# Token normalisations on the scalar engine one block per slot, the quantised weight's transpose later

## The chip, the cores and the metric

The kernel runs on one core of a Trainium2 chip. The metric is the device time of one execution in microseconds (us); three timed executions of the kernel before gave 262.58, 263.46 and 263.66 us, median 263.46. Engines are named as in the profile: PE is TensorE, ACT is ScalarE, DVE is VectorE, POOL is GpSimd, SP is the engine whose queue issues most of the DMAs.

## The reference

The input x is 4 batches of 512 tokens of 128 numbers. With ln(t) = (t - mean) / sqrt(var + 1e-5) over the 128 numbers of a token:

```python
xn   = ln(x)                                     # plain, no gain
a    = ln(xn) * g1 + b1                          # a second normalisation
attn = window_attention(a)                       # 16 heads of 8, window 128, blocks of 128
ssm  = linear_attention(a)                       # elu + 1.0001, chunks of 128, running state
x1   = xn + (attn @ Wp_a + bp_a + ssm @ Wo_s + bo_s) @ Wo + bo
mlp  = gelu((ln(x1) * gm + bm) @ W1 + b1m) @ W2 + b2m
ffn  = fake_fp8(xn) @ fake_fp8(weight).T + bias  # one scale for each whole tensor, from its largest magnitude
out  = x + (x1 + mlp) + ffn
```

fake_fp8 scales by 448 / max|t|, rounds to fp8 e4m3 and scales back.

## The kernel before

A batch has 4 blocks of 128 tokens. The window attention of a batch is cut into 14 tiles (`TILES`: 2 for the first block, 4 for each of the other three), so there are 56 tiles, `NTILE = 56`. Every engine runs one loop over slots `s` from -7 to 57 and issues in each slot what belongs to it: the order on each engine is written out by hand, and the constants `..._AT` say in which slot a step stands. Engines meet by semaphores only. So an instruction whose semaphore isn't there yet holds up all that stands behind it on its engine.

In slot s PE issues `exp_scores(s)` (L450), `max_scores(s + 7)` while that tile exists (so up to slot 48), `window_out(s - 2)` (L490), in eight of a batch's slots `lin_scores` (L469) and, two slots later, `lin_out` (L505), and then steps for the next batch: the transposes of its tokens (`turn_tokens`, L357), four projections (L363), values (L369), keys (`turn_keys`, L377). ACT drains the scores: `exp_tile` (L1088) and `copy_lin` (L1095). DVE finds the row maxima (`top`, L1438), POOL masks (L934 to L948). Score tiles share two PSUM buffers `sc0` and `sc1` in turn; the small results (transposes, projections) share two buffers `misc0` and `misc1` in turn, so a step that opens one waits until the buffer of the last but one has been drained.

ACT also normalises tokens, in `norm` (its ACTIVATE is L1238): for batches 1 to 3 `x1_all = ln(ln(x))` (constant `XH_AT`), needed by `turn_tokens(b)` in slot 14(b-1), and for all four `xn_all = ln(x)` in place (`XN_AT`), needed by POOL's `residual(b)` in slot 6 for batch 0 and in slot 12, 26, 40 for the others. A call of `norm` is four ACTIVATEs, one for each block of 128 tokens, one behind the other at the end of the slot: x1 of batches 1, 2, 3 in slots -2, 12, 23, xn of batches 0 to 3 in slots 2, 11, 24, 37.

Near the end of the loop the tail is prepared. DVE finishes the inverse roots of the hidden normalisation in slots 49 and 51 (`ROOT_AT = 51`, L1313 to L1315), normalises batch 0 for the MLP (`norm_tokens(0)`, L1550, it signals `h_ready`), and in slot `QUANT_W_AT = 52` quantises the weight in five instructions (L1476 to L1481, it signals `wq_ready`). Between its slots 52 and 55 DVE has nothing else; in slot 55 it does `normalise(14)` (L1459, L1462) and then quantises the tokens of batch 0. PE issues `turn_quantised_weight` (L606) in slot 53, which waits for `wq_ready`, and behind it in the same slot `turn_hidden_in(0)` (L620), which waits for `h_ready`. In slot 54 follow `exp_scores(54)`, `window_out(52)`, `lin_scores`, `state_out` (L517) and `to_tokens(14)` (L526); in slot 55 `exp_scores(55)`, `window_out(53)`, `lin_out`, `to_columns(14)` (L533, it waits for DVE's `normalise(14)`) and the first MLP product `expand(0, 0)` (L628, it waits until ACT has copied the transposed batch 0, `columns_in(0)`, L1206); in slot 56 `window_out(54)`, `lin_out`, `turn_hidden_in(1)` and `expand(0, 1)`; in slot 57 `window_out(55)` and `turn_quantised(0)` (L612). Then comes the rest of the MLP and of the quantised product, for four batches, with the last unit's outputs between them, starting with `expand(1, 0)`.

Of the kernel before, what the change touches and what calls it, by code (L numbers as in the profile page):

```python
# [30 lines left out]
ACT = mybir.ActivationFunctionType  # L31
# [10 lines left out]
def attention_block_kernel(nc, x, g1, b1, Wqkv_a, bqkv_a, Wp_a, bp_a, Wqkv_s, bqkv_s, Wo_s, bo_s,  # L42
                           Wo, bo, gm, bm, W1, b1m, W2, b2m, ffn_w, ffn_b, out):
    B, L, D = x.shape
    N = L // C
# [23 lines left out]

    KT_AT, KV_AT = -6, -3  # L70
    LATE_COLS_AT, LATE_MIX_AT, LATE_B1_AT = 1, 3, 14
    XH_AT = {1: -2, 2: 12, 3: 23}
    XN_AT = {0: 2, 1: 11, 2: 24, 3: 37}
    RESIDUAL_0_AT = 6
    KEEP_AT = {-7: 2, -6: 2, -5: 3, -4: 3, -2: 3, -1: 3, 0: 2, 1: 2}

    AMAX_AT = (B - 1) * NT + 1
    QUANT_W_AT = NTILE - 4
    QUANT_AT = [NTILE - 1, NTILE, NTILE + 1]
    STATS_AT = [(B - 1) * NT, (B - 1) * NT + 5, (B - 2) * NT + MIX_AT + 1]  # L80
    ROOT_AT = NTILE - 5
    NORM_AT = [ROOT_AT + 1, NTILE - 1]
    EXPAND_AT = {NTILE - 1: (0, 0), NTILE: (0, 1)}
    RE = 4
    RL = 3
# [1 line left out]
    with ExitStack() as ctx:  # L87
# [232 lines left out]
        def _(pe):  # L320
# [372 lines left out]
            for s in range(-LEAD, END + 1):  # L693
                if 0 <= s < NTILE:
                    exp_scores(s)
                if s + LEAD < NTILE:
                    max_scores(s + LEAD)

                for b in range(B):
                    for m in range(N):  # L700
                        if s == b * NT + CT_AT[m] + 1:
                            turn_maxima(b * N + m)
                if 0 <= s - LAG < NTILE:
                    window_out(s - LAG)
                for b in range(B):
                    for t in range(NLIN):
                        if s == b * NT + LIN_AT[t] + LAG:
                            lin_out(b, t)
                for b in range(B):
                    for t in range(NLIN):  # L710
                        if s == b * NT + LIN_AT[t]:
                            lin_scores(b, t)
                if s == KT_AT:
                    turn_keys(0)
                if s == KV_AT:
                    key_values(0)
                if s == LATE_COLS_AT:
                    late_columns()
                if s == LATE_MIX_AT:
                    late_mix()  # L720
                if s == LATE_B1_AT:
                    late_b1()
                for b in range(B):
                    for m in range(1, N):
                        if s == b * NT + FIRST[m] + LAG:
                            state_out(b, m)
                for b in range(1, B):
                    prepare(b, s - (b - 1) * NT)
                for b in range(B):
                    for m in range(N):  # L730
                        if s == b * NT + NAT_AT[m]:
                            to_tokens(b * N + m)
                        if s == b * NT + OT_AT[m]:
                            to_columns(b * N + m)
                    if s == b * NT + MIX_AT:
                        mix(b)
                if s in KEEP_AT:
                    keep_going(KEEP_AT[s])
                if s == AMAX_AT + B:
                    turn_amax()  # L740
                if s == AMAX_AT + B + 2:
                    spread_amax()
                if s == QUANT_W_AT + 1:
                    turn_quantised_weight()
                if s == QUANT_AT[0] + 2:
                    turn_quantised(0)
                for b in range(2):
                    if s == NORM_AT[b] + 1:
                        turn_hidden_in(b)
                if s in EXPAND_AT:  # L750
                    pe.wait_ge(w1_ready, 1)
                    expand(*EXPAND_AT[s])
# [235 lines left out]
        def _(act):  # L988
# [230 lines left out]
            def norm_hidden(b):  # L1219
                act.wait_ge(h_root, 1)  # L1220
                if b >= 2:
                    wait_misc_full(act, ("hT", b - 2))
                for n in range(N):
                    t = b * N + n
                    ins = nc.scalar.activation(hn[b % 2][:, n, :], x1_all[:, b, n, :], ACT.Identity,
                                               bias=shift[:, 0, t:t + 1], scale=rs[:, 0, t:t + 1])
                ins.then_inc(h_ready, 1)

            def norm(dst, b, k):
                act.wait_ge(root_ready, 2 if b else 1)  # L1230
                if k == 0:
                    if b:
                        act.wait_ge(xh_ready, b)
                    else:
                        act.wait_ge(xh_chunk, N)
                for n in range(N):
                    t = b * N + n
                    ins = nc.scalar.activation(dst[:, b, n, :], xn_all[:, b, n, :], ACT.Identity,  # L1238
                                               bias=shift[:, k, t:t + 1], scale=rs[:, k, t:t + 1])
                return ins  # L1240

            for s in range(-LEAD, END + 1):
                for b in range(B):
                    for m in range(N):
                        if s == b * NT + DONE[m] + 1:
                            save_acc(b * N + m)
                        if s == b * NT + OT_AT[m] + 1:
                            save_columns(b * N + m)
                for b in range(1, B):
                    prepare(b, s - (b - 1) * NT)  # L1250
                if 0 <= s < NTILE:
                    exp_tile(s)
                for b in range(B):
                    for m in range(N):
                        if s == b * NT + CT_AT[m] + 1:
                            maxima_copied(b * N + m)
                late_copies(s)
                for b in range(B):
                    for t in range(NLIN):
                        if s == b * NT + LIN_AT[t]:  # L1260
                            copy_lin(b, t)
                for b in range(1, B):
                    prepare_rests(b, s - (b - 1) * NT)
                for b in range(B):
                    if b and s == XH_AT[b]:
                        norm(x1_all, b, 1).then_inc(xh_ready, 1)
                    if s == XN_AT[b]:
                        norm(xn_all, b, 0).then_inc(xn_ready, 1)
                if s == QUANT_W_AT + 2:
                    wait_misc_full(act, "wqT")  # L1270
                    nc.scalar.activation(wqT[:, :], misc_of("wqT")[:, 0:C // 2].bitcast(BF16), ACT.Copy)\
                        .then_inc(misc_free("wqT"), 1)
                if s == NORM_AT[1]:
                    norm_hidden(1)
                for b in range(2):
                    if s == NORM_AT[b] + 2:
                        columns_in(b)

            gelus(0, 0)
            save_acc(B * N - 1)  # L1280
# [403 lines left out]
```

## Time and profile before

| | us |
|---|---|
| timed executions | 262.58, 263.46, 263.66 |
| profiled execution, its own time | 266.1 |
| its span, first to last instruction | 264.3 |
| busy PE / DVE / ACT / POOL | 220.4 / 184.4 / 174.4 / 155.2 |

The profile is of one execution, and that one took 266.1 us, 2.6 us over the median of the timed ones; 1.8 us of it lie outside the span. No engine is busy all the time: the kernel is a mesh of waits, and the slots are read best by the starts of the 56 `exp_tile` instructions on ACT (39.2 us for slot 0, 221.6 us for slot 55), since each stands in a known slot.

### The profile page before, as it was taken

The page shows a single profiled execution, that of the slowest core. Times are in us where ns is not written, and L with a number is a line of the kernel's source. Part 1 is how long each engine was busy: PE and PEld are TensorE (multiplying, and loading weights), DVE is VectorE, ACT ScalarE, POOL GpSimd, SP SyncE. Part 2 cuts the span into 40 slices and gives each one's busy share as a digit, 9 for nine tenths or more (in the row PEclk, how much of TensorE's full clock was granted, in tenths as well). Part 3 has the DMA queues.
Part 4 walks back from the last instruction along what each step waited for, and adds up shares of the span by engine and source line. Part 5 has one row for each costly group of instructions (what it writes and reads, how often), then busy time and mean ns, then how long its engine had stood idle before and what let it go on. Part 6 is the DMA issues. An engine that isn't in the chain of part 4 may idle for free.

```text
span 264.3 us, 8423 instructions
## 1 busy us (share of the span) xinstructions
PE 220.4 (83%) x3241; PEld 149.6 (57%) x3241; DVE 184.4 (70%) x831; ACT 174.4 (66%) x300; POOL 155.2 (59%) x203
## 2 busy tenths in 40 slices
PE   4996767989697978997789799698788939899994
PEld 4653244655474645765565466476566625489754
DVE  7978994759756574798565478757896864959432
ACT  5675457886769767679777667867575827744530
POOL 8053206788876676568787755878755836112063
PEclk9996899999979999999999999799999988999999
DMA  5755733440551035004402510440000500001012
GB/s 143 185 158 142 199 86 92 120 125 4 151 137 41 15 106 141 2 21 114 115 15 74 133 43 4 122 125 5 4 5 0 163 5 2 1 0 42 0 42 79
DMA packets 26258, 19.56 MB, mean 74 GB/s; under 512 B 4453, under 2 KB 26090, under 8 KB 26218
## 3 DMA queue, kind: packets, MB, share of 16 engines
q1 hardware_dynamic: 24770, 18.88, 26.3%
q8 instruction: 26, 0.43, 0.7%
q10 hardware_dynamic: 1448, 0.14, 0.4%
q14 instruction: 14, 0.11, 0.2%
HBM read 3.42 MB, written 1.05 MB: 17 GB/s over the span
## 4 chain that ended last, share of the span: by engine, by line
PE 49%; DVE 23%; ACT 18%; issue 7%; DMA 1%; ACTq 1%; DVEq 0%
DVE masked_s L1438 8%; ACT pe_ring L1088 6%; PE acc L647 6%; PE acc L490 5%; PE sc L628 5%; PE sc L469 4%; PE misc L363 4%; PE sc L450 4%; PE acc L505 3%; PE sc L432 2%; PE misc L526 2%; PE acc L517 2%; ACT pl_ring L1095 2%; PE misc L549 2%; DVE rest L1362 1%
## 5 line engine op out<-in xcount | busy, mean ns | idle before, releaser
L1438 DVE CUSTOM_DVE_ANT_0 masked_s<-sc,mask_band 128x192 bf16<-128x192 f32 x192 | 56.9, 353 | 24.7 <-PE sc L432 24.4
L1088 ACT ACTIVATE pe_ring<-sc 128x1024 f32<-128x1024 f32 x56 | 57.5, 1027 | 18.9 <-PE sc L450 18.6
L940 POOL TENSOR_SCALAR_AFFINE_SELECT pe_ring<-pe_ring 128x512 f32<-128x512 f32 x48 | 30.7, 640 | 36.0 <-ACT pe_ring L1088 35.8
L1095 ACT ACTIVATE pl_ring<-sc 128x1024 f32<-128x1024 f32 x32 | 32.8, 1024 | 14.1 <-PE sc L469 14.1
L948 POOL TENSOR_SCALAR_AFFINE_SELECT pl_ring<-pl_ring 128x1024 f32<-128x1024 f32 x32 | 35.0, 1094 | 10.4 <-ACT pl_ring L1095 10.4
L490 PE MATMUL acc<-pe_ring,v 128*32 128x128 f32 x896 | 37.3, 286 | 0.0
L942 POOL TENSOR_SCALAR_AFFINE_SELECT pe_ring<-pe_ring 128x512 f32<-128x512 f32 x48 | 30.8, 641 | 0.0
L450 PE MATMUL sc<-stack 64*128 64x128 bf16 x448 | 22.9, 223 | 4.5 <-DVE maxc L1438 3.9
L490 PEld LDWEIGHTS acc<-pe_ring,v 128*32 128x32 f32 x896 | 21.7, 111 | 8.1 <-issue 1.0
L450 PEld LDWEIGHTS sc<-stack 64*128 64x128 bf16 x448 | 13.2, 96 | 18.9 <-issue 18.2
L432 PE MATMUL sc<-stack 64*64 64x192 bf16 x384 | 17.5, 258 | 4.7 <-DVE maxc L1438 3.5
L1438 DVE DVE_READ_ACCUMULATOR2_ANT maxc<- 128x1 f32 x256 | 21.2, 83 | 0.0
L505 PE MATMUL acc<-pl_ring,v 128*32 128x128 f32 x512 | 20.7, 281 | 0.0
L918 POOL TENSOR_TENSOR parts<-rest,parts 128x512 bf16<-128x512 f32 x16 | 19.9, 1241 | 1.3
L469 PE MATMUL sc<-stack 64*128 64x128 bf16 x256 | 12.9, 221 | 8.4 <-ACT pe_ring L1088 8.3
L916 POOL CAST parts<-rest 128x512 bf16<-128x512 f32 x16 | 10.2, 639 | 12.6 <-DVE rest L1352 8.1
L363 PE MATMUL misc<-xT,w_cols 128*128 128x512 f32 x32 | 16.9, 621 | 0.6 <-ACT stack L1023 0.5
L1459 DVE RECIPROCAL rden<-misc 128x32 f32<-128x32 f32 x16 | 5.7, 355 | 16.6 <-PE misc L526 16.2
L469 PEld LDWEIGHTS sc<-stack 64*128 64x128 bf16 x256 | 7.3, 95 | 16.1 <-ACT pe_ring L1088 13.8
L628 PE MATMUL sc<-stack,w 128*128 128x512 f32 x32 | 15.2, 603 | 1.3 <-ACT stack L1215 0.7
L505 PEld LDWEIGHTS acc<-pl_ring,v 128*32 128x32 f32 x512 | 15.3, 114 | 0.1
L1113 ACT ACTIVATE oT<-misc 128x256 f32<-128x256 f32 x16 | 6.1, 380 | 13.9 <-PE misc L533 13.9
(195 smaller groups left out, 465.6 us busy)
## 6 DMA issues: line engine op xcount, KB each, us to landing
stack<-parts SPq DMA_DIRECT2D x96, 128.0 KB, 2.5
stack<-zeros SPq DMA_DIRECT2D x11, 128.0 KB, 2.7
rest<-L_attn_x SPq DMA_DIRECT2D x4, 256.0 KB, 3.8
out<-phi_q SPq DMA_DIRECT2D x4, 256.0 KB, 2.3
xn_all<-L_attn_x SPq DMA_DIRECT2D x3, 256.0 KB, 4.6
w<-L_attn_W SPq DMA_DIRECT2D x2, 256.0 KB, 3.3
xn_all<-L_attn_x SPq DMA_DIRECT2D x4, 64.0 KB, 2.0
stack<-c_cols SPq DMA_DIRECT2D x16, 16.0 KB
```

Source lines behind the costliest of these rows:

```text
L363: nc.tensor.matmul(m[:, :], w_cols[:, i, :], xT[:, :], start=True, stop=True).then_inc(misc_full, 1)
L450: ins = nc.tensor.matmul(dst[:, s * 512 + o:s * 512 + o + C], k[s * ROWS:(s + 1) * ROWS, h, key * C:(key + 1) * C], q[s * ROWS:(s + 1) * R ...
L469: ins = nc.tensor.matmul(dst[:, o:o + C], k[s * ROWS:(s + 1) * ROWS, 4 * tau + j, n * C:(n + 1) * C], q[s * ROWS:(s + 1) * ROWS, 4 * tau + ...
L490: ins = nc.tensor.matmul(a[32 * ct:32 * ct + 32, u * C:(u + 1) * C], v[b % 2][:, key, 0, o:o + 32], p[:, src:src + C], start=first_in(U, c ...
L505: ins = nc.tensor.matmul(a[32 * j:32 * j + 32, 256 + u * C:256 + (u + 1) * C], v[b % 2][:, n, 1, o:o + 32], p[:, u * 512 + j * C:u * 512 + ...
L628: ins = nc.tensor.matmul(dst[:, j * 512:(j + 1) * 512], w1[:, k * P:(k + 1) * P], hT[b % 2], start=True, stop=True)
L940: pool.affine_select(out=prev, in_=prev, pattern=[[0, 4], [-1, C]], compare_op=ALU.is_gt, fill=0.0, base=0, channel_multiplier=1)
L942: pool.affine_select(out=cur, in_=cur, pattern=[[0, 4], [1, C]], compare_op=ALU.is_ge, fill=0.0, base=0, channel_multiplier=-1).then_inc(e ...
L948: pool.affine_select(out=p, in_=p, pattern=[[0, 8], [1, C]], compare_op=ALU.is_ge, fill=0.0, base=0, channel_multiplier=-1).then_inc(lin_m ...
L1088: nc.scalar.activation(dst, src, ACT.Exp).then_inc(sc_free(use), 1)
L1095: nc.scalar.activation(pl_ring[:, lt % RL, :], sc_of(use)[:, :], ACT.Copy).then_inc(sc_free(use), 1)
L1438: ins = nc.vector.tensor_tensor_reduce(out=masked_s[:, g % 2, o:o + w], in0=sc_of(use)[:, o:o + w], in1=mask, scale=1.0, scalar=2 * NEG, o ...
```

## The change

Each of the token normalisations gets a slot of its own for each block; the two constants hold four slots for each batch. The quantisation of the weight moves one slot on (DVE 52 to 53), its transpose on PE from slot 53 to 56 and its copy on ACT from 54 to 57. The transposes of batch 0's hidden tokens move from slot 53 to 54 on PE and their copy on ACT from 54 to 55; on ACT the copies `columns_in` now stand ahead of `norm_hidden(1)` in slot 55. The order in which the `misc` buffers are opened changes with it: before weight, hidden 0, nat 14, oT 14, hidden 1, quantised 0; after it nat 14, hidden 0, oT 14, weight, hidden 1, quantised 0.

```diff
-    XH_AT = {1: -2, 2: 12, 3: 23}
-    XN_AT = {0: 2, 1: 11, 2: 24, 3: 37}
+    XH_AT = {1: (-2, -2, -2, -2), 2: (10, 10, 11, 12), 3: (14, 15, 16, 17)}
+    XN_AT = {0: (0, 1, 3, 5), 1: (6, 7, 9, 9), 2: (17, 18, 19, 19), 3: (24, 25, 26, 28)}
...
-    QUANT_W_AT = NTILE - 4
+    QUANT_W_AT, TURN_W_AT = NTILE - 3, NTILE
...
-    NORM_AT = [ROOT_AT + 1, NTILE - 1]
+    NORM_AT = [NTILE - 3, NTILE - 1]
...
-                if s == QUANT_W_AT + 1:
+                if s == TURN_W_AT:
                     turn_quantised_weight()
...
-            def norm(dst, b, k):
-                act.wait_ge(root_ready, 2 if b else 1)
-                if k == 0:
+            def norm(dst, b, n, k):
+                if n == 0:
+                    act.wait_ge(root_ready, 2 if b else 1)
+                if n == 0 and k == 0:
...
-                for n in range(N):
-                    t = b * N + n
-                    ins = nc.scalar.activation(dst[:, b, n, :], xn_all[:, b, n, :], ACT.Identity,
-                                               bias=shift[:, k, t:t + 1], scale=rs[:, k, t:t + 1])
-                return ins
+                t = b * N + n
+                return nc.scalar.activation(dst[:, b, n, :], xn_all[:, b, n, :], ACT.Identity,
+                                            bias=shift[:, k, t:t + 1], scale=rs[:, k, t:t + 1])
...
-                    if b and s == XH_AT[b]:
-                        norm(x1_all, b, 1).then_inc(xh_ready, 1)
-                    if s == XN_AT[b]:
-                        norm(xn_all, b, 0).then_inc(xn_ready, 1)
-                if s == QUANT_W_AT + 2:
+                    for n in range(N):
+                        if b and s == XH_AT[b][n]:
+                            ins = norm(x1_all, b, n, 1)
+                            if n == N - 1:
+                                ins.then_inc(xh_ready, 1)
+                        if s == XN_AT[b][n]:
+                            ins = norm(xn_all, b, n, 0)
+                            if n == N - 1:
+                                ins.then_inc(xn_ready, 1)
+                if s == TURN_W_AT + 1:
                     wait_misc_full(act, "wqT")
...
-                if s == NORM_AT[1]:
-                    norm_hidden(1)
                 for b in range(2):
                     if s == NORM_AT[b] + 2:
                         columns_in(b)
+                if s == NORM_AT[1]:
+                    norm_hidden(1)
```

## Rows read from the trace of the kernel before

**Rows 1.** The page: the span, and busy time, share, instructions of PE.
```profile
span 264.3 us, 8423 instructions
...
PE 220.4 (83%) x3241; PEld 149.6 (57%) x3241; DVE 184.4 (70%) x831; ACT 174.4 (66%) x300; POOL 155.2 (59%) x203
```

**Rows 2.** Waits: who waited for whom, us in total, times, longest.
```profile
PE misc L606 <- DVE wq L1481: 4.7, 1, 4.7
```

**Rows 3.** PE's timeline, slots 53 to 57: start, us, instructions, idle before.
```profile
210.84 0.40 PE L469 MATMUL sc<-stack 64*128 64x128 bf16 x8
215.94 0.23 PE L606 MATMUL misc<-ident,wq 128*128 128x128 bf16 x1 [4.71 <-DVE wq L1481]
...
222.47 0.44 PE L533 MATMUL misc<-ident,nat 128*128 128x128 f32 x2
222.75 1.88 PE L628 MATMUL sc<-stack,w 128*128 128x512 f32 x4
...
229.59 1.95 PE L628 MATMUL sc<-stack,w 128*128 128x512 f32 x4 [0.74 <-ACT stack L1215]
```

**Rows 4.** DVE's timeline at the end of the loop and in the tail.
```profile
212.60 1.83 DVE L1550 TENSOR_SCALAR stack<-x_all,mv,rs 128x128 f32<-128x128 f32 x4
...
214.44 0.27 DVE L1476 TENSOR_SCALAR k_nat<-wf,fscale 128x128 f32<-128x128 f32 x1
...
215.59 0.29 DVE L1481 TENSOR_TENSOR wq<-k_nat,xT 128x128 bf16<-128x128 f32 x1
221.24 0.36 DVE L1459 RECIPROCAL rden<-misc 128x32 f32<-128x32 f32 x1 [5.35 <-PE misc L526]
221.63 0.42 DVE L1462 TENSOR_TENSOR nat<-misc,rden 128x256 f32<-128x256 f32 x1
...
246.58 1.11 DVE L1550 TENSOR_SCALAR stack<-x_all,mv,rs 128x128 f32<-128x128 f32 x4
```

**Rows 5.** POOL's timeline: its selects of slot 53.
```profile
211.91 0.64 POOL L942 TENSOR_SCALAR_AFFINE_SELECT pe_ring<-pe_ring 128x512 f32<-128x512 f32 x1
212.49 1.09 POOL L948 TENSOR_SCALAR_AFFINE_SELECT pl_ring<-pl_ring 128x1024 f32<-128x1024 f32 x1
```

**Rows 6.** ACT's timeline around slot 54.
```profile
212.46 0.48 ACT L1104 ACTIVATE acc_s<-acc,eps_col 128x256 f32<-128x256 f32 x1
217.69 1.02 ACT L1088 ACTIVATE pe_ring<-sc 128x1024 f32<-128x1024 f32 x1 [4.75 <-PE sc L450]
```

**Rows 7.** Windows: slots 11-13, 22-24, 25-27, 36-38; length, busy, clock.
```profile
76.11:86.41 10.30, 8.44 (x170) 6.29 (x174) 5.28 (x31) 8.86 (x17) 7.30 (x9) 1.00 0.26 71
113.81:125.76 11.95, 9.51 (x188) 6.65 (x188) 10.12 (x52) 10.66 (x21) 8.58 (x11) 1.00 0.31 80
125.76:134.24 8.48, 7.15 (x131) 5.39 (x134) 4.85 (x27) 6.09 (x9) 6.96 (x9) 1.00 0.30 80
160.99:173.05 12.06, 9.74 (x160) 6.64 (x163) 9.37 (x45) 9.29 (x17) 8.64 (x12) 0.86 0.30 80
```

**Rows 8.** ACT's timeline: normalisation blocks, and idle time that stands between them.
```profile
52.13 1.03 ACT L1088 ACTIVATE pe_ring<-sc 128x1024 f32<-128x1024 f32 x1 [0.77 <-PE sc L450]
...
78.70 1.64 ACT L1238 ACTIVATE xn_all<-xn_all,shift,rs 128x128 f32<-128x128 f32 x4
...
83.29 1.64 ACT L1238 ACTIVATE x_all<-xn_all,shift,rs 128x128 f32<-128x128 f32 x4
...
96.90 1.03 ACT L1088 ACTIVATE pe_ring<-sc 128x1024 f32<-128x1024 f32 x1 [0.63 <-PE sc L450]
99.75 0.38 ACT L1113 ACTIVATE oT<-misc 128x256 f32<-128x256 f32 x1 [1.82 <-PE misc L533]
...
129.32 1.02 ACT L1088 ACTIVATE pe_ring<-sc 128x1024 f32<-128x1024 f32 x1 [0.39 <-PE sc L450]
...
172.55 0.60 ACT L1069 ACTIVATE k_nat<-misc 128x512 f32<-128x512 f32 x1 [1.49 <-PE misc L377]
```

**Rows 9.** The chain of waits: start, us, what; slots 0 and 28.
```profile
42.00 0.59 ACT xT L1037
42.59 0.93 ACT pe_ring L1088
...
136.05 0.62 ACT pl_ring L1095
```

## The prediction

> **What bounds the kernel now.** I read the page first: in a span of 264.3 us PE is busy 83%, the others 59 to 70% [rows 1]. So no engine is a bound by itself, and what counts is which wait stands at the end of each chain. The second view is that of the waits. There one wait sticks out because it happens once: PE waits 4.7 us for the quantised weight, `wq` [rows 2]. The third view, PE's timeline, shows where. The last score tile of slot 53 starts at 210.84 and ends at 211.24; then PE has nothing until 215.94, when the weight's transpose starts [rows 3]. ACT has no scores for 4.75 us for the same reason [rows 6]. DVE's timeline shows why `wq` is late: DVE isn't idle, it works off a chain (inverse roots, four normalisations of batch 0 from 212.60, then the five steps of the weight from 214.44 to 215.88) [rows 4]. None of slot 54's score work needs that chain.
>
> The fourth view is windows by slot. The same 3 slots of two batches differ only by what stands in them. Slots 11 to 13 take 10.30 us, slots 25 to 27 take 8.48 [rows 7], and so do slots 39 to 41. The first hold two blocks of four normalisations (1.64 us each, at 78.70 and 83.29) [rows 8], the others none. So these two blocks cost 10.30 - 8.48 = 1.82 us now. Slots 22 to 24 (two blocks, 11.95), and slots 36 to 38 (one block, 12.06) [rows 7] take the same time: the blocks there lie in idle time, such as the 1.49 us for which ACT waits for the keys' transpose when no block is there [rows 8].
>
> **The tail part, step by step** (times of the profiled execution, as they would be if nothing earlier moved). PE leaves slot 53 at 211.24 and doesn't wait for `wq`.
> - Slot 54: the exponential's scores and `window_out(52)` need only what is there. The linear scores need the buffer that ACT empties just before `save_acc(14)`, whose second half starts at 212.46 and ends at 212.94 [rows 6]; the unit's transpose needs that too. ACT does exp 54 from 212.94, instead of 217.69: 4.75 us sooner.
> - The next thing late is `h_ready`, the end of DVE's four normalisations: 212.60 + 1.83 = 214.43 [rows 4]. `turn_hidden_in(0)` stands now behind slot 54's work, where before it was behind `wq`. PE arrives at about 213.9 and waits about 0.6 us. Behind it on PE is slot 55's exp tile.
> - DVE does the weight's five steps straight after, as before (nothing stands between DVE's slots 52 and 55), then `normalise(14)`. In the trace the steps take 215.88 - 214.44 = 1.44 us while POOL is idle: it ended its selects at 212.49 + 1.09 = 213.58 [rows 5] and got the next tile only after 218.7. Now POOL will be masking tile 54, slot 54's linear tile and tile 55 at just this time. The trace has no run of these steps under POOL. Bounds: nothing at one end. The nearest row is L1550, the same four instructions of 1.83 us beside POOL and 1.11 us without it [rows 4], a ratio of 1.65; 1.44 x 0.65 = 0.9 us. At the other end every one of the five steps waits for one whole select of 0.64 us [rows 5]: 3.2 us. I take 0.9. A gain I exclude, as the steps run without idle now.
> - `wq` is then ready at 214.44 + 1.44 + 0.9 = 216.8. `normalise(14)` takes from 221.24 to 222.05 = 0.81 [rows 4], so it ends at 217.6. PE has by then done slot 55's other work (about 216.5) and does `to_columns(14)` at 217.65 instead of 222.47. `expand(0,0)` came 0.28 later, 222.75 [rows 3]: now 217.95. It also needs the copy of the transposed batch 0 on ACT, behind exp 55; that ends near 217.1, so it isn't the last. The gain here is 222.75 - 217.95 = 4.8 us.
> - Slot 56 now holds the weight's transpose, 0.1 us of pitch. `wq` is a microsecond and more old then, and the copy of the weight on ACT fits ahead of that of batch 1. `turn_hidden_in(1)` opens its buffer after ACT's copy of unit 14's columns, which ACT does behind `norm_hidden(1)` near 219; PE comes for it near 220.8. The rest, down to `expand(1,0)` at 229.59 [rows 3] and to the end, is the same sequence behind the same predecessors, so it moves as a whole. Tail: 4.8 - 0.1 = **4.7 us** less; the bounds give 4.8 + 0.9 - 0.1 = 5.6 and 4.7 + 0.9 - 3.2 = 2.4.
>
> At the point between the two bounds a rule of the Trainium skill speaks. What the row shows: four equal instructions of DVE stretch by 65% beside POOL [rows 4]. By "SBUF — State Buffer", section "Who interferes with whom", DVE and GpSimd have a port pair that is locked for a whole instruction, and a DVE instruction with two SBUF inputs, or in a two-port mode, waits for a GpSimd one that reads SBUF until it ends. By that rule the upper bound of 3.2 us could be met here, since all five steps read SBUF and POOL's selects do too; the trace's 65% is far below one select for each instruction.
>
> **The spread part.** 24 ACTIVATEs move (the four of slot -2 stay); one costs 1.64 / 4 = 0.41 us of ACT [rows 8]. Between 24 x 0 and 24 x 0.41 = 9.8 us lies the whole price, so I go by slots.
> - Taken out: the blocks of slots 11 and 12. One single is left at the end of each, and the same places in slots 25 and 26 have 0.39 us of ACT idle before the next exponential (129.32 is one) [rows 8]. So slots 11 to 13 go to 8.48: **-1.8**. The blocks of slots 2, 23, 24 and 37: 0, as they lie in idle time (slot 3 ends with 0.77 us of idle before 52.13 [rows 8], and the chain of waits goes around slot 2's block). One small loss: slots 36 to 38 show a clock of 0.86 and take 12.06, slots 22 to 24 show 1.00 and take 11.95 [rows 7], and the latter will look like the former: **+0.1**.
> - Hidden where it goes: slots 3, 5, 6, 7, 9, 10 (ahead of ACT's waits for PE), 14 to 19 (0.63 us before 96.90 and 1.82 us before 99.75 are two of the waits there [rows 8]), 24, 25 and 26. In slots 9, 17 and 19 two stand together, 0.82 us, ahead of 1.1 us of idle or more. In slots 5 and 6 three lie ahead of 0.8 us, partly used. Cover is thin in slots 6, 25 and 26: **+0.1**. If all this cover were gone each would cost 0.41.
> - On the path: in slot 0 and slot 28 the chain goes from ACT's copy of the linear tile (136.05) straight to the copy of the transposed tokens (42.00) and the next exponential (42.59) [rows 9]; a single stands just between. 2 x 0.41 = **+0.8**. Slot 1's stands before a wait of 0.26 us: 0.41 - 0.26 = **+0.15**.
> Sum: -1.8 + 0.1 + 0.1 + 0.8 + 0.15 = **-0.65 us**, bounds -1.8 (all the rest hidden) and about +0.8 (twice the singles' prices at the thin places). POOL's `residual` and DVE's maxima of `xn_all` get their inputs before they ask for them, as every batch's last single stands before slots 6, 12, 26, 40 and 43. No DMA is moved.
>
> **Sum.** 266.1 - 4.7 - 0.65 = 260.75 in the profiled execution. That one was 2.6 us above the median of the timed ones; on the median of 263.46 it is 263.46 - 5.35 = **258.1 us**, 2.0% less.
>
> **Rivals.**
> - A: *the cover of DVE is gone.* POOL's selects hold up the weight's steps by the whole 3.2 us, and `normalise(14)` with them. For it: POOL will be busy there for the first time. Against it: the ratio of 1.65. Tail gain 2.4, total 2.4 + 0.65 = 3.05: 260.4 us.
> - B: *more is gained.* DVE isn't slowed and the singles of slots 0 and 28 get absorbed later in the slots: 5.6 + 1.8 = 7.4: 256.1 us. Against it: the chain of waits goes through both places.
> - C: *the wait changes its name only.* PE waits as long for `h_ready` as it did for `wq`, so that the tail gains nothing: 263.46 - 0.65 = 262.8 us, no change that can be told. Against it: DVE ends the normalisations at 214.43, and slot 54's work, some 2.5 us, is done under them.
> - D, the other side: *singles land on ACT's path.* Every ACTIVATE in a slot that ACT bounds delays the next exponential, hence the score buffer, hence PE. Price 24 x 0.41 = 9.8, of which the 1.8 of slots 11 and 12 are paid now: +8.0 - 4.7 = +3.3: 266.8 us. It decides from (4.7 + 1.8) / 24 = 0.27 us for each single. For it: slots 15 and 29 have no idle before their exponentials. Against it: in most slots named above ACT waits for PE right behind the place.
>
> **Numbers.** Forecast 0.65, A 0.13, B 0.12, C 0.06, D 0.04. A change within 0.5% (1.3 us) can't be told from none in this kernel. Faster: forecast, A and B, 0.90; same: C, 0.06; slower: D, 0.04. The range takes in A and B: 255.9 to 261.0 us.
>
> **What would show it.** In the profile after: PE's wait before L606 is gone, and one under 1 us before L620 has come, behind `to_tokens(14)` (right), or one of 3 us and more (C). DVE's five steps for the weight take about 2.3 us; 1.4 speaks for B, over 4 for A. From exp 53 to exp 54 on ACT it is 3 us, not 7.8. Slots 11 to 13 take about 8.5 us; slots 0 and 28 0.4 more than before. The prediction is wrong if the slots 14 to 19 grow by more than 0.5 us together, or if the tail behind `expand(0,0)`, 264.3 - 222.75 = 41.5 us of span, gets longer than 42.

## The result, and the profile after

| | before | changed |
|---|---|---|
| median of 20 timed executions, us | 263.55 | 262.73 |
| lowest to highest, us | 262.58 to 266.91 | 260.51 to 266.55 |
| profiled execution / its span, us | 266.1 / 264.3 | 261.06 / 259.3 |

The ratio, taken over the executions within 1.5% of each kernel's fastest, is 0.9937, 95% interval 0.9913 to 0.9961: 0.6% or 1.7 us faster. That is below 2%, the mark from which a change is told with certainty, and the two medians are only 0.8 us apart; the sign is clear, the size lies between 0.8 and 1.7 us. 5.35 us had been forecast. The two profiled executions differ by 5.0 us, but they don't stand for their kernels: that of before lies 2.6 us above its median, that of after 1.7 us below.

The page after:

```profile
span 259.3 us, 8419 instructions
...
PE 218.2 (84%) x3237; PEld 148.6 (57%) x3241; DVE 184.6 (71%) x831; ACT 174.6 (67%) x300; POOL 154.0 (59%) x203
```

PE's timeline after, from slot 53's last score tile to the second MLP batch's first product (answers [rows 3]; start, us, instructions, idle before). Lines of the code are one to five further down than before (L629 is L628 of before), and in the kernels with added matmuls up to three more:

```profile
207.47 0.40 PE L470 MATMUL sc<-stack 64*128 64x128 bf16 x8
...
211.42 0.66 PE L621 MATMUL misc<-ident,stack 128*128 128x128 f32 x4 [0.96 <-DVE stack L1555]
...
215.82 0.41 PE L534 MATMUL misc<-ident,nat 128*128 128x128 f32 x2 [2.41 <-DVE nat L1467]
216.07 2.81 PE L629 MATMUL sc<-stack,w 128*128 128x512 f32 x4
...
220.52 0.23 PE L607 MATMUL misc<-ident,wq 128*128 128x128 bf16 x1
...
224.55 1.96 PE L629 MATMUL sc<-stack,w 128*128 128x512 f32 x4 [0.73 <-ACT stack L1216]
```

The reader sees three things. The wait for `wq`, 4.71 us, is gone: the weight's transpose at 220.52 waits for nothing. Two waits on DVE have come, 0.96 us for batch 0's normalisation and 2.41 us for unit 14's columns. And the first MLP product behind them takes 2.81 us where the same four matmuls took 1.88 [rows 3].

DVE's timeline after (answers [rows 4]):

```profile
209.21 2.15 DVE L1555 TENSOR_SCALAR stack<-x_all,mv,rs 128x128 f32<-128x128 f32 x4
211.28 0.61 DVE L1644 SCALAR_TENSOR_TENSOR shift<-mv,rs 128x12 f32<-128x12 f32 x1
211.81 1.18 DVE L1481 TENSOR_SCALAR k_nat<-wf,fscale 128x128 f32<-128x128 f32 x1
213.03 0.23 DVE L1482 TENSOR_SCALAR xT<-k_nat 128x128 int32<-128x128 int32 x1
213.29 0.23 DVE L1484 TENSOR_SCALAR xT<-xT 128x128 f32<-128x128 f32 x1
213.56 0.76 DVE L1485 TENSOR_TENSOR k_nat<-k_nat,xT 128x128 f32<-128x128 f32 x1
214.35 0.60 DVE L1486 TENSOR_TENSOR wq<-k_nat,xT 128x128 bf16<-128x128 f32 x1
214.88 0.34 DVE L1464 RECIPROCAL rden<-misc 128x32 f32<-128x32 f32 x1
215.25 0.42 DVE L1467 TENSOR_TENSOR nat<-misc,rden 128x256 f32<-128x256 f32 x1
```

ACT's timeline after, around slot 54 (answers [rows 6]): exp 54 starts 2.90 us behind exp 53, not 7.78, and exp 55 waits 1.05 us because PE waits for batch 0's normalisation:

```profile
209.44 1.04 ACT L1089 ACTIVATE pe_ring<-sc 128x1024 f32<-128x1024 f32 x1
...
212.45 1.02 ACT L1089 ACTIVATE pe_ring<-sc 128x1024 f32<-128x1024 f32 x1 [1.05 <-PE sc L451]
```

POOL's timeline after, in the same stretch (answers [rows 5]):

```profile
210.55 0.74 POOL L941 TENSOR_SCALAR_AFFINE_SELECT pe_ring<-pe_ring 128x512 f32<-128x512 f32 x1 [0.35 <-ACT pe_ring L1089]
...
211.83 1.09 POOL L949 TENSOR_SCALAR_AFFINE_SELECT pl_ring<-pl_ring 128x1024 f32<-128x1024 f32 x1
213.54 0.64 POOL L941 TENSOR_SCALAR_AFFINE_SELECT pe_ring<-pe_ring 128x512 f32<-128x512 f32 x1 [0.62 <-ACT pe_ring L1089]
214.12 0.68 POOL L943 TENSOR_SCALAR_AFFINE_SELECT pe_ring<-pe_ring 128x512 f32<-128x512 f32 x1
```

The weight's first step, which takes 0.27 us alone [rows 4], takes 1.18 us and ends at 212.99, as POOL's select of 1.09 us ends at 212.92. The second and third step run in POOL's gap and take 0.23 us each, as before. The last two take 0.76 and 0.60 us instead of 0.29, and each ends 0.14 to 0.15 us behind a select. The five steps take 214.95 - 211.81 = 3.14 us instead of 1.44.

Windows after: slots 8 to 10, 11 to 13, 22 to 24, 32, and 36 to 38 (answers [rows 7]; length, busy, granted clock as the third number from the right):

```profile
64.06:75.07 11.01, 8.70 (x168) 6.11 (x172) 9.35 (x46) 9.23 (x16) 8.55 (x12) 1.00 0.45 124
75.07:83.55 8.48, 7.97 (x165) 5.94 (x154) 5.62 (x32) 6.84 (x12) 7.52 (x10) 1.00 0.35 96
110.93:121.71 10.78, 8.46 (x160) 5.88 (x162) 9.12 (x45) 8.31 (x13) 7.94 (x10) 1.00 0.29 77
144.17:149.54 5.37, 4.71 (x48) 2.83 (x42) 1.26 (x9) 2.88 (x5) 2.73 (x4) 0.68 0.32 86
158.90:169.68 10.78, 8.47 (x160) 5.87 (x162) 9.12 (x45) 7.93 (x12) 7.94 (x10) 1.00 0.29 78
```

Slots 11 to 13 take 8.48 us, the same to 0.01 as forecast. But slots 22 to 24 and 36 to 38 take 10.78, where 12.05 had been forecast, and slot 32 takes 5.37, where it took 3.80 before, at a clock of 0.68 in the mean: a part of it ran at 1.2 GHz instead of 2.4. This profile also answers two of the signs that the prediction names: slots 14 to 19 haven't grown (22.09 us before, 22.08 after), but from `expand(0,0)` to the end it takes 259.3 - 216.07 = 43.2 us, longer than the 42 named there as a sign of a wrong prediction.

### The profile page after: what moved, and what is told of

Same layout as the page of the kernel before. It is cut to its first block, busy times and chain, and to the rows that moved or that the text cites. A ratio compares the mean times of both kernels' runs of the same rounds, so it can differ in the third digit from the quotient of the medians.

```text
span 259.3 us, 8419 instructions
## 1 busy us (share of the span) xinstructions
PE 218.2 (84%) x3237; PEld 148.6 (57%) x3241; DVE 184.6 (71%) x831; ACT 174.6 (67%) x300; POOL 154.0 (59%) x203
## 3 DMA queue, kind: packets, MB, share of 16 engines
HBM read 3.42 MB, written 1.05 MB: 17 GB/s over the span
## 4 chain that ended last, share of the span: by engine, by line
PE 46%; DVE 27%; ACT 16%; issue 8%; DMA 1%; ACTq 1%; DVEq 0%
DVE masked_s L1443 9%; ACT pe_ring L1089 6%; PE acc L648 6%; PE sc L629 5%; PE acc L491 4%; PE misc L364 4%; PE sc L470 4%; PE sc L451 3%; PE acc L506 3%; PE sc L433 2%; PE acc L518 2%; PE misc L527 2%; PE misc L550 2%; PE sc L666 2%; ACT pl_ring L1096 1%
## 5 line engine op out<-in xcount | busy, mean ns | idle before, releaser
L491 PE MATMUL acc<-pe_ring,v 128*32 128x128 f32 x896 | 36.5, 281 | 0.0
L451 PE MATMUL sc<-stack 64*128 64x128 bf16 x448 | 22.3, 218 | 3.9 <-DVE maxc L1443 3.9
L451 PEld LDWEIGHTS sc<-stack 64*128 64x128 bf16 x448 | 12.9, 94 | 17.8 <-issue 17.1
L506 PE MATMUL acc<-pl_ring,v 128*32 128x128 f32 x512 | 20.1, 276 | 0.0
L470 PE MATMUL sc<-stack 64*128 64x128 bf16 x256 | 12.9, 221 | 7.4 <-ACT pe_ring L1089 7.0
L364 PE MATMUL misc<-xT,w_cols 128*128 128x512 f32 x32 | 17.8, 650 | 0.6 <-ACT stack L1024 0.5
L629 PE MATMUL sc<-stack,w 128*128 128x512 f32 x32 | 16.2, 635 | 1.3 <-ACT stack L1216 0.7
```

Of the source, the lines that this page charges most:

```text
L364: nc.tensor.matmul(m[:, :], w_cols[:, i, :], xT[:, :], start=True, stop=True).then_inc(misc_full, 1)
L451: ins = nc.tensor.matmul(dst[:, s * 512 + o:s * 512 + o + C], k[s * ROWS:(s + 1) * ROWS, h, key * C:(key + 1) * C], q[s * ROWS:(s + 1) * R ...
L470: ins = nc.tensor.matmul(dst[:, o:o + C], k[s * ROWS:(s + 1) * ROWS, 4 * tau + j, n * C:(n + 1) * C], q[s * ROWS:(s + 1) * ROWS, 4 * tau + ...
L491: ins = nc.tensor.matmul(a[32 * ct:32 * ct + 32, u * C:(u + 1) * C], v[b % 2][:, key, 0, o:o + 32], p[:, src:src + C], start=first_in(U, c ...
L506: ins = nc.tensor.matmul(a[32 * j:32 * j + 32, 256 + u * C:256 + (u + 1) * C], v[b % 2][:, n, 1, o:o + 32], p[:, u * 512 + j * C:u * 512 + ...
L629: ins = nc.tensor.matmul(dst[:, j * 512:(j + 1) * 512], w1[:, k * P:(k + 1) * P], hT[b % 2], start=True, stop=True)
```

## The experiments

Times of "slots 0 to 53" are from the start of the first `exp_tile` on ACT to that of slot 53; "from slot 53 to the end" is the rest of the span. Where two exponentials are shown as one line, the start of slot 53 is read to 0.04 us. "Half clock" is a stretch in which the profile shows TensorE's granted clock at 0.5 (1.2 GHz). Ratios are to the kernel before, run beside.

**First four kernels: the parts alone, the change again, the weight behind normalise(14).**

The spread alone: the change without its tail, so (the diff also puts `norm_hidden(1)` back ahead of `columns_in`, which is left out here)

```diff
-    QUANT_W_AT, TURN_W_AT = NTILE - 3, NTILE
+    QUANT_W_AT, TURN_W_AT = NTILE - 4, NTILE - 3
-    NORM_AT = [NTILE - 3, NTILE - 1]
+    NORM_AT = [ROOT_AT + 1, NTILE - 1]
```

> The single normalisations as in the changed kernel, the tail as before. Theory 1 (both parts pay, and the spans of single executions differ by where TensorE's clock stands at 0.5): slots 11 to 13 lose 1.8 us, slots 23 and 24, and 37 and 38, about 1 us each in an execution at full clock there, slot 28 gains 0.4; against the kernel before, -3.3 us in the profile at equal clocks, -1.5 to -3.3 in the timed median. Theory 2 (the prediction's: blocks of slots 23, 24, 37 were hidden): -0.7 us in the timed median.

Measured: 265.2 us, ratio 1.0034 (1.0002 to 1.0066). A little *slower* than before (a difference far below 2%, its interval just clear of 1), which neither theory had. Its tail takes 54.37 us, as before's (54.38), and its profiled execution was a long one, 267.3 us. Slots 11 to 13 gain against before (9.10 us instead of 10.30), but slots 10, 11, 24, 25, 38, 39 and 44 are longer than in the changed kernel's profile, at half clock.

The tail alone: the change with `XH_AT` and `XN_AT` back to blocks of four.

```diff
-    XH_AT = {1: (-2, -2, -2, -2), 2: (10, 10, 11, 12), 3: (14, 15, 16, 17)}
-    XN_AT = {0: (0, 1, 3, 5), 1: (6, 7, 9, 9), 2: (17, 18, 19, 19), 3: (24, 25, 26, 28)}
+    XH_AT = {1: (-2,) * 4, 2: (12,) * 4, 3: (23,) * 4}
+    XN_AT = {0: (2,) * 4, 1: (11,) * 4, 2: (24,) * 4, 3: (37,) * 4}
```

> The four-block normalisations as before, the tail as in the changed kernel. Theory 1 (PE's wait moves to the columns of unit 14, behind the weight's steps on DVE that POOL slows, and is 2.4 us there): PE waits 1.0 us before the transposes of batch 0 and 2.4 us before those of unit 14; timed median 0.5 to 2 us below the kernel before. Theory 2 (the prediction's): 4.7 us below, with 1.1 us of wait at unit 14's columns.

Measured: 262.3 us, ratio 0.9944 (0.9906 to 0.9982), with PE's waits of 1.0 and 2.4 us where theory 1 put them. From slot 53 to the end 52.74 us, the changed kernel's profile 52.72, before's 54.38. So the tail's part of the change is worth 1.65 us in every profile, and the timed ratio, 0.9944 beside 0.9937 and 0.9925 for the whole change, leaves nearly nothing for the other part.

The changed kernel itself:

> The changed kernel itself, beside the others on one chip and with a second profile. Theory 1: the order and the waits are the same as in its first profile, but the stretches at half clock stand at other places or are of another number, and slots without one agree within 0.05 us. Theory 2 (the executions differ by something else): same clock stretches, other waits. Time 0.5 to 2 us below the kernel before.

Measured: 261.82 us, ratio 0.9925 (0.9887 to 0.9962). Every slot up to 53 is within 0.03 us of the first profile, slot 32 took 5.35 us again, and from slot 53 to the end it took 52.72 again. The half clock stood at the same place as in the first profile, not at another one as theory 1 had it.

The weight behind `normalise(14)`:

```diff
-    QUANT_W_AT, TURN_W_AT = NTILE - 3, NTILE
+    QUANT_W_AT, TURN_W_AT = NTILE - 1, NTILE
```

> The changed kernel, but DVE quantises the weight in slot 55, behind normalise(14) and ahead of the tokens of batch 0. Theory 1 (the weight's five steps under POOL, 3.1 us, hold up normalise(14) and PE with it): the 2.4 us wait before unit 14's transposes goes, the first MLP product then waits for ACT's copy of batch 0 and comes 2.1 us sooner; 2 us below the changed kernel, up to 3.5 if the half-clock stretch behind the wait goes too. Theory 2 (the wait doesn't matter, something later is the bound): within 0.5 us of the changed kernel.

Measured: 259.92 us, ratio 0.9852 (0.9808 to 0.9895). PE's timeline of this kernel:

```profile
212.78 0.66 PE L621 MATMUL misc<-ident,stack 128*128 128x128 f32 x4 [0.96 <-DVE stack L1555]
...
214.71 0.44 PE L534 MATMUL misc<-ident,nat 128*128 128x128 f32 x2
215.42 1.96 PE L629 MATMUL sc<-stack,w 128*128 128x512 f32 x4 [0.28 <-issue]
...
222.36 1.95 PE L629 MATMUL sc<-stack,w 128*128 128x512 f32 x4 [0.74 <-ACT stack L1216]
```

The wait of 2.41 us is gone, the first product takes 1.96 us, and from it to the next batch's it is 6.94 us, not 8.48. From slot 53 to the end: 49.17 us, 3.55 less than the changed kernel's profile. The timed median is 1.9 us under that of the changed kernel run beside: a part is given back in the loop, which in this profile took 168.69 us with half clock in slots 23 to 25, 1.0 more than the changed kernel's. The weight's five steps were on the path to unit 14.

**The second four: is it the clock, and what is the spread worth?**

Added matmuls in place of the wait, in the changed kernel:

```diff
                         if s == b * NT + OT_AT[m]:
+                            if b * N + m == B * N - 2:
+                                for _ in range(9):
+                                    nc.tensor.matmul(acc[0][:, :], ones16[:, 0:P], ones16[:, :], start=True, stop=True)
                             to_columns(b * N + m)
```

> The changed kernel with nine more bf16 matmuls of 512 columns on PE (into a PSUM bank that is free there, result unused) ahead of unit 14's transposes in slot 55, where PE waits 2.4 us; they take some 2.1 us at full clock. Theory 1 (1.6 us of the expected gain was lost because the half-clock stretch that followed the long wait now lies on the first MLP product and slot 56): the granted clock stays at 1 there, the first MLP product takes 1.9 us instead of 2.8 and the way from it to the next batch's first product 6.8 to 6.9 us instead of 8.5, so 1.6 us less than the changed kernel. Theory 2 (the clock is not the cause, the waits on ACT and DVE are): the way stays at 8.5, no gain.

Measured: 261.43 us, ratio 0.9878 (0.983 to 0.9926). PE's timeline of this kernel:

```profile
216.10 1.89 PE L737 MATMUL acc<-ones 128*128 128x512 bf16 x8 [0.16 <-issue]
218.36 0.41 PE L534 MATMUL misc<-ident,nat 128*128 128x128 f32 x2 [0.37 <-DVE nat L1470]
218.60 1.88 PE L629 MATMUL sc<-stack,w 128*128 128x512 f32 x4
...
225.46 1.10 PE L629 MATMUL sc<-stack,w 128*128 128x512 f32 x2 [0.73 <-ACT stack L1219]
```

The wait for `nat` lasts as long as before, but PE works in it, the first product is at 1.88 us, and the way to the next batch's is 6.86 us. From slot 53 to the end 51.10 us, 1.62 less than the changed kernel. That splits the 3.55 us of the kernel before this one: 1.62 the clock, 1.93 the wait. Inside the loop this execution had half clock in the same places as that of the spread alone, 170.71 us for slots 0 to 53. So the timed gain is less clear: by the ratios 0.5%, or 1.2 us, with intervals that overlap.

No spread, but the weight behind `normalise(14)` (the tail alone with the edit of `QUANT_W_AT` above):

> Normalisations in blocks of four as in the kernel before, the tail as in the kernel with the weight quantised behind normalise(14). Theory 1 (spreading saves 1.9 us at full clock, in slots 10 to 13 and 23, 24, and gives most of it back, since spread kernels show half-clock stretches inside the loop more often): 0.3 to 1 us slower than the spread one (259.9), and at full clock its slots 0 to 53 take 168.05 us against 166.2. Theory 2 (the spread pays in full): 1.9 us slower, 261.8. Theory 3 (the spread costs, as the run of the spread alone shows, 1.2 us): 258.7.

Measured: 260.41 us, ratio 0.9807 (0.9755 to 0.986). By the ratios it is no slower than the spread one (0.9852), whose interval overlaps: theory 2 is out, 1 and 3 stay open. Its profile had half clock in slots 10, 11, 24 and 38 and took 170.96 us for slots 0 to 53.

No single in slots 0 and 28:

```diff
-    XN_AT = {0: (0, 1, 3, 5), 1: (6, 7, 9, 9), 2: (17, 18, 19, 19), 3: (24, 25, 26, 28)}
+    XN_AT = {0: (1, 3, 3, 5), 1: (6, 7, 9, 9), 2: (17, 18, 19, 19), 3: (24, 24, 25, 26)}
```

> The kernel with the weight quantised behind normalise(14), and no single normalisation in slots 0 and 28: batch 0 in slots 1, 3, 3, 5, batch 3 in slots 24, 24, 25, 26. Theory 1 (these two stood on the chain, 0.38 us each, and slots 1 and 24 have cover): slot 0 takes 3.30 instead of 3.68, slot 28 3.20 instead of 3.58, the others stay; 0.8 us less, 259.1. Theory 2 (the delay comes back in slots 1 and 24 to 26): those grow by what slots 0 and 28 lose, no gain.

Measured: 258.83 us, ratio 0.9788 (0.9745 to 0.9832). Slot 0 takes 3.30 us and slot 28 takes 3.20, slots 1, 3, 25 and 26 haven't moved by more than 0.01, slot 24 is 2.85 instead of 2.61. So 0.76 - 0.24 = 0.5 us in the profile, not the 0.8 of theory 1: in slot 24 the second single isn't covered.

The kernel before, for a second profile:

> The kernel before itself, for a second profile. Theory 1 (the executions of one kernel differ only by their half-clock stretches): slots without one agree with the first profile within 0.05 us; slots 10 and 38 take 2.6 and 2.4 us where the clock is 1 instead of 3.87 and 3.68. Theory 2 (slots 10 and 38 are always that long before): 3.9 and 3.7 us again.

Measured: the profiled execution took 262.78 us, span 261.0. Windows of it: slots 0 to 53, 10 to 13, 23 and 24, 37 and 38:

```profile
38.55:206.58 168.03, 143.49 (x2664) 97.46 (x2669) 118.68 (x593) 126.47 (x202) 122.34 (x155) 1.00 0.27 72
71.59:84.36 12.77, 10.88 (x223) 7.98 (x226) 7.51 (x40) 11.05 (x20) 10.23 (x13) 1.00 0.38 103
115.86:123.71 7.85, 5.72 (x135) 3.75 (x131) 6.53 (x29) 7.36 (x16) 6.25 (x9) 1.00 0.44 118
163.03:169.72 6.69, 4.69 (x107) 2.99 (x109) 5.38 (x22) 5.94 (x12) 5.63 (x7) 1.00 0.45 120
```

The first profile of the same kernel over the same slots:

```profile
39.18:209.91 170.73, 146.25 (x2665) 99.27 (x2669) 118.90 (x593) 126.53 (x202) 122.60 (x155) 0.98 0.26 71
```

The same instructions took 168.03 us at a clock of 1 and 170.73 us with two stretches at half clock. Slot 10 is 2.62 instead of 3.87, slot 11 4.60 instead of 4.75, slot 38 2.44 instead of 3.68; these are 2.64 of the 2.70 us between them. The two spans differ by 3.3 us; the other 0.6 lie ahead of slot 0. And the wait of ACT for the keys in slot 38, 1.49 us [rows 8], was this:

```profile
165.47 1.64 ACT L1238 ACTIVATE xn_all<-xn_all,shift,rs 128x128 f32<-128x128 f32 x4
...
169.22 0.60 ACT L1069 ACTIVATE k_nat<-misc 128x512 f32<-128x512 f32 x1 [0.25 <-PE misc L377]
```

0.25 us. The idle time that I had taken for cover was, but for these 0.25 us, PE at half clock.

**The last three: keeping the clock inside the loop.** Four added matmuls at five places, in the kernel with both edits above:

```diff
                         if s == b * NT + OT_AT[m]:
+                            if b * N + m in (1, 3, 5, 7, 9):
+                                for _ in range(4):
+                                    nc.tensor.matmul(acc[1][:, :], ones16[:, 0:P], ones16[:, :], start=True, stop=True)
                             to_columns(b * N + m)
```

> The fastest kernel so far (weight quantised behind normalise(14), no single in slots 0 and 28), with four matmuls of 512 bf16 columns more on PE ahead of the transposes of units 1, 3, 5, 7, 9 (slots 9, 17, 23, 31, 37, into a free bank, result unused), where PE waits 1.05 to 1.14 us for DVE. Theory 1 (the stretches at half clock inside the loop follow these waits, and cost the spread kernel 1.5 to 4.5 us in an execution): none inside the loop in the profile, slots 0 to 53 take 165.7 us plus at most 0.5, timed median 1 to 2.5 us under the same kernel without them. Theory 2 (they are not tied to these waits): stretches at half clock inside the loop as before, time the same or up to 1 us more.

> The same four matmuls at the same places, but the normalisations in blocks of four (weight quantised behind normalise(14)). Theory 1: no stretch at half clock inside the loop, slots 0 to 53 take 168.0 us plus at most 0.5, and the spread kernel with the matmuls is 2.0 to 2.4 us faster than this one, the whole worth of the spread. Theory 2: this one is within 1 us of the spread one, as without the matmuls.

> The fastest kernel so far once more, beside the two with the added matmuls on one chip. Theory 1: slots without a half-clock stretch as in its first profile within 0.05 us, slots 0 and 28 at 3.30 and 3.20 us, at least one stretch inside the loop; 1 to 2.5 us above the one with the matmuls. Theory 2: the same time as that one.

| | us, median | ratio to before, interval | slots 0-53 in the profile | half clock there |
|---|---|---|---|---|
| spread, added matmuls | 256.75 | 0.9725 (0.9689 to 0.9761) | 165.67 | none |
| blocks of four, added matmuls | 258.28 | 0.9784 (0.9748 to 0.982) | 168.04 | none |
| spread, without them | 259.7 | 0.9823 (0.9774 to 0.9872) | 168.15 | two stretches |

Windows of the spread kernel with the matmuls, slots 0 to 53 and the rest:

```profile
40.72:206.39 165.67, 147.49 (x2679) 98.97 (x2689) 119.30 (x593) 126.66 (x202) 121.91 (x155) 1.00 0.27 73
206.39:255.55 49.16, 42.79 (x401) 31.39 (x401) 32.91 (x72) 25.71 (x46) 17.60 (x19) 1.00 0.10 29
```

PE's timeline of it in slot 31:

```profile
143.26 0.81 PE L737 MATMUL acc<-ones 128*128 128x512 bf16 x3 [0.16 <-issue]
144.24 0.41 PE L534 MATMUL misc<-ident,nat 128*128 128x128 f32 x2 [0.17 <-DVE rest L1360]
...
146.68 0.40 PE L470 MATMUL sc<-stack 64*128 64x128 bf16 x8 [0.66 <-ACT pe_ring L1092]
147.01 0.71 PE L518 MATMUL acc<-phi_q,state 128*128 128x128 f32 x4
147.56 1.02 PE L364 MATMUL misc<-xT,w_cols 128*128 128x512 f32 x2
```

The trace shows three of the four added matmuls here, and 20 weight loads for all five places. The added work lies wholly in the wait for DVE, and no slot is longer for it by more than 0.01 us. What theory 1 says of the profiles holds for all three. Two of its timed differences came out otherwise: the kernel with the matmuls is 2.95 us under the same one without them, where 1 to 2.5 had been expected, and 1.5 us under the one with blocks of four, where 2.0 to 2.4 had been. In the profiles the second difference is lost ahead of the loop: slot 0 starts at 40.72 us in the spread kernel and at 39.34 in the other, 1.38 us apart, which leaves 1.0 of the 2.37 us in the spans. PE's opening matmuls show why; the same three, in the kernel with blocks of four and in the spread one:

```profile
9.96 0.82 PE L657 MATMUL acc<-ones 128*128 128x512 bf16 x3
...
10.44 1.46 PE L657 MATMUL acc<-ones 128*128 128x512 bf16 x3
```

In the first they take 0.82 us, in the second 1.46: by the length of its matmuls PE was at its full rate from about 9.3 us in the one execution and from 13.8 in the other. The two programs don't differ there, so this part isn't the spread's.

All six timed executions of the spread kernel with the matmuls lie between 255.81 and 257.36, where those of the same kernel without the matmuls reach from 256.28 to 261.83 in its two rounds of runs. With the clock held, the spread is worth 168.04 - 165.67 = 2.37 us in the profile (it has 0.5 us more than the one of the change, by the moved singles), and 1.5 us between the medians. This kernel is 6.8 us faster than the one before and 5 to 6 faster than the changed one (261.8 and 262.7 in its two series, on other chips).

The same length of slots 0 to 53, from all profiles:

| | no half clock inside | with half clock |
|---|---|---|
| blocks of four | 168.03, 168.05, 168.04 | 170.73, 170.96 |
| spread as in the change | (166.2, by taking slot 32's excess off) | 167.74, 167.73, 168.69, 170.72, 170.71 |
| spread, slots 0 and 28 cleared | 165.67 | 167.21, 168.15 |

## Why the prediction was wrong, point by point

The sign was right and the size wrong: 258.1 forecast, 262.73 measured, outside the range of 255.9 to 261.0. The time is that of rival C, 262.8, but not by its mechanism: there PE was to wait as long for `h_ready` as it had for `wq`, and it waited 0.96 us. Rival A had the right place and about half of its 3.2 us. Two steps made the miss: the tail gained 1.66 us instead of 4.7, less than the lower bound of 2.4, and the loop lost to the clock what the spread gained. By steps:

*The wait for the weight ends, and `h_ready` is late next:* right. About 0.6 us of wait was forecast there, 0.96 came: the four normalisations took 2.15 us instead of 1.83.

*DVE's way to unit 14, 216.8 and 217.6 in before's times:* too short by 1.44 us. Against slot 53's start it ended 215.67 - 206.54 = 9.13 us on, forecast 217.6 - 209.91 = 7.7. Of it 0.3 is the normalisations, 0.45 the `shift` instruction (0.61 us instead of 0.16, ending as POOL's select of 211.24 to 211.87 ends; I had its delay at nothing), 0.8 the five steps: 3.14 us, forecast 2.34, rival A 4.64; `normalise(14)` took 0.1 less. The ratio of 1.65 was a wrong reading of the row. It is the mean of four unlike instructions, as two of them show by themselves:

```profile
212.60 1.07 DVE L1550 TENSOR_SCALAR stack<-x_all,mv,rs 128x128 f32<-128x128 f32 x1
...
213.59 0.33 DVE L1550 TENSOR_SCALAR stack<-x_all,mv,rs 128x128 f32<-128x128 f32 x1
```

The first took 1.07 us and ended at 213.67, just behind POOL's select that ended at 213.58 [rows 5]; the other three, with POOL idle, took 0.33 each. So the trace of before did have one short step that waited out a whole select, and one of 1.09 us, longer than the 0.64 I had as the worst. The same was seen after: the first of the weight's steps stood until POOL's select had ended, and two (0.23 us each, at 213.03 and 213.29) ran in a gap of POOL's and weren't stretched at all. That agrees with the rule quoted ahead from the Trainium skill ("SBUF — State Buffer", section "Who interferes with whom") for the last two steps, which read two tensors. The first reads one, and so do the four normalisations; by the rule they wait only in a two-port mode, and that they ran in one no row shows. That all five steps read SBUF, as I argued, isn't enough for the rule. So `expand(0,0)` gained 12.84 - 9.53 = 3.3 us, not 4.8.

*"The rest moves as a whole":* wrong, and with 1.64 us the larger of the tail's two misses (the other is 1.5). From `expand(0,0)` to `expand(1,0)` it took 8.48 us instead of 6.84, 1.64 us back; the added matmuls show that this is the clock and nothing else (6.86 us with them). Before, the stretch at half clock that followed the wait of 4.7 us lay on slot 54. The window of the kernel before from 216.0 to 220.6:

```profile
216.00:220.60 4.60, 4.02 (x42) 2.72 (x42) 0.00 (x0) 2.39 (x4) 1.50 (x3) 0.63 0.00 0
```

The mean clock is 0.63 there. I had counted those microseconds as saved, by putting full-clock times into the new sequence; but a wait of 0.96 and one of 2.41 us stood in it, and the half clock followed them as well, now on the heaviest matmuls. Tail: forecast 4.7, measured 3.31 - 1.64 = 1.67; behind `expand(1,0)` it is 34.7 us in both.

*Blocks of slots 11 and 12, -1.8:* right: 10.15 at full clock to 8.48 is -1.67, of which the two singles in slot 10 take 0.23 back.

*Blocks of slots 23, 24 and 37 hidden:* wrong for 23 and 24. At full clock on both sides slots 23 and 24 go from 7.85 to 6.68 us, -1.17; slots 37 and 38 from 6.69 to 6.68, nothing, as said. The slots I compared them with were at a clock of 0.86 [rows 7]. I saw that, and priced it at 0.1. That equal lengths came from an ACT path in one and a slow PE in the other, the chain of waits would have told: it runs through the normalisations of slots 23 and 24. The chain of waits of the kernel before:

```profile
119.43 1.02 ACT pl_ring L1095
120.45 0.45 ACT x_all L1238 x2
...
121.12 0.87 ACT x_all L1238 x2
...
124.51 0.89 ACT xn_all L1238 x2
```

*Singles on the path in slots 0 and 28, 0.4 each:* right, 0.38 and 0.38, and given back when they were moved. Slot 1's 0.15 was nothing, slots 6, 25 and 26 nothing. In sum the spread is worth 1.88 us at full clock (168.05 to 166.17), forecast 0.65.

*No cost by the clock inside the loop:* wrong, and it decided the result. All seven profiles of spread kernels without added matmuls inside the loop have half clock there, at a cost of 1.5 to 4.6 us; of five profiles of kernels with blocks of four, three have none, one of these with the added matmuls, and two lose 2.7 and 2.9 us. A part of the reason shows: the spread takes away the ACT work beside which a slow PE costs nothing. A stretch on slot 24 made it 3.68 us instead of 3.60 with the blocks, and slots 24 and 25 of a spread kernel 7.53 us instead of 6.18 (the kernel with the nine added matmuls). The timed executions bear out that the spread meets half clock more often. The mean granted clock, for blocks of four and for the spread, is 0.975 (54 executions) and 0.961 (12) with the tail of before, 0.978 (12) and 0.970 (29) with that of the change, 0.978 (6) and 0.969 (6) with the weight behind `normalise(14)`. So the 1.88 us are given back on most executions: at full clock inside the loop both parts together would bring 1.66 + 1.88 = 3.5 us, and the ratio shows 1.7. Of the rivals, D had the sign of the spread's part (alone it costs 0.3%), but not for its reason: the singles don't delay the exponentials.

*The sum against the profiled execution:* its 266.1 us held 2.7 us of half clock inside the loop, and 0.6 us ahead of slot 0, over the second profile. The clock of 0.86 in [rows 7] showed one such stretch; its price took a second profile of the same kernel.

Open: why the spread kernel meets half clock more often. PE's waits are the same in both (1.14 us and 0.66 us in slots 31 and 32, in the second profile of before and in the changed one), so it isn't that the spread adds idle time there. The kernel with the moved singles had its stretch in slot 32 in one profile, in slots 23, 24, 37 and 38 in the other, with the same instructions. The start of the loop differs too, but it wasn't varied alone, so the cause stays open beyond the part told above.

## What to carry to other kernels

A wait that is removed gives its length only up to the next one on the same engine, and the half-clock stretch that followed it is saved only if the new waits don't bring one back: price the new sequence at both clock levels. Idle time that seems to cover a step counts only if the clock is 1 in the stretch it is read from; compare slots at the same clock, or take a second profile of the same kernel, before calling a block hidden. A mean over several instructions hides a wait of one of them: look at each before scaling by it. Where PE must wait for about a microsecond or more in every round, a few unneeded matmuls into a free bank cost nothing there and were worth 1.7 to 3 us in the spread kernel, as much as the whole change or more. With blocks of four it was 0.6 us by the ratios, whose intervals overlap.

## What the runs showed of the hardware

Outside the stretches at half clock the executions agree to a surprising degree: slot by slot within 0.03 us, and from slot 53 to the end 54.38, 54.39, 54.37 us in three profiles of the old tail, 52.72, 52.74, 52.72 in three of the new, 49.14 to 49.17 in the six of kernels with the weight behind `normalise(14)`. The stretch ahead of slot 0 doesn't agree: in eight profiles, where the trace's first stretch at full clock begins at 7.8 to 9.3 us, it took 38.34 to 39.34 us, in the five others, where that stretch begins at 12.9 to 14.0 us, 40.22 to 40.72. The scatter of the timed runs (262.6 to 266.9 us for one kernel) has, as far as the profiles show, these two sources, the number and place of the half-clock stretches and the start. The kernel before shows the second by itself: its 32 executions at a mean clock of 0.979 to 0.981 in the experiments fall into 262.55 to 263.04 us (11) and 264.54 to 265.09 us (21), with none between. That the 2 us between the groups are the start is an inference, as the timed executions have no trace. A stretch costs by what it lies on: 1.6 us on slot 32, 1.1 to 1.4 on slots 10 and 11, 0.1 on slot 24 where ACT's blocks are the path.
